# Opening, attention's entry and last stores of a graph, feed-forward and attention kernel reordered

### What is the reference?

```python
x = x + graph(ctx, layernorm(x), Wq, Wk, gamma)   # (1-g)*ln(x) + g*(A + A.T)/2, A: sigmoid(sim) of the top 30% of a row
# feed-forward on layernorm(x), activations in 8 bits per row, weights ternary by mean |w|
gate, up = bitlinear(xn, w_gate), bitlinear(xn, w_up)            # 512 -> 2048
x = x + bitlinear(fwht(silu(gate) * up), w_down)                 # Hadamard over 2048, then 2048 -> 512
x = x + attention(layernorm(x), ctx, ctx)                        # 32 query heads of 16, 8 key and value heads
# the last product: operands rounded to fp8 e4m3 with one scale each
x = x + bf16(fp8(layernorm(x)) @ fp8(weight).T * scales)
```

### Which lines change?

In the opening, the first four copies of the second weight go from VectorE to ScalarE, and all eight of the third weight to ScalarE (four before), in step 2 instead of step 1 and with two PSUM banks in turn instead of three. The pieces of `between` stand in other quarters on all engines; the additions of the second batch's graph rows stand behind the rounding of tile 0. The column sums of the third weight are taken in step 3, at quarter 1, and read by VectorE at quarter 2. The transposed sums of tile 0 have a buffer of their own, and tile 2 uses tile 0's inner buffer.

At the attention's entry, ScalarE scales the last tile's rows behind the first four exponentials, and TensorE transposes the tile before it at quarter 2 of step 1 instead of quarter 6. At the attention's end VectorE adds the last quotient itself. SyncE stores X of the first three batches during the attention. The last three tiles' products are added to X by VectorE in SBUF and stored plainly by SyncE; the last tile goes in two halves, and its transposition stands behind the product of the tile before it.

```diff
@@ -116,6 +116,7 @@
...
         m["ZR"] = w.take([P], parts=TB * G)
+        m["out"], m["x_out"] = out, stack.enter_context(nc.semaphore("x_stored"))
         m["ld"] = [stack.enter_context(nc.semaphore(f"stacks_loaded_{n}")) for n in range(4)]
@@ -163,6 +164,14 @@
...
                          .rearrange("(h r) s -> r h s", r=HD)).then_inc(m["ld"][d], 16)
+
+
+DIRECT = 3
+
+
+def store_rows(sp, m, i):
+
+    sp.dma_start(m["out"][i // TB, (i % TB) * P:(i % TB + 1) * P, :], m["X"][:, i, :]).then_inc(m["x_out"], 16)
@@ -210,7 +219,7 @@
...
-        return k < NW or k >= 2 * NW and k % 2 == 1
+        return k < NW + 4 or k >= 2 * NW
@@ -233,7 +242,11 @@
...
-        return HA if t == 0 else HB if t == 1 else H0[:, t % 2, :, :]
+        return HA if t in (0, 2) else HB if t == 1 else H0[:, t % 2, :, :]
+
+    def zt(t):
+
+        return Z0 if t == 0 else ZT
@@ -241,7 +254,7 @@
...
-        return ps[:, 4 + (k % 4 if k < 2 * NW else (k - 2 * NW) % 3), :]
+        return ps[:, 4 + k % (4 if k < 2 * NW else 2), :]
@@ -267,6 +280,7 @@
...
     YC, HQ = early.take([4, 512]), early.take([4, 512])
+    Z0 = HQ[:, 0:2, :].rearrange("p n (a b) -> p n a b", a=4)
     assert early.at <= a.at
@@ -451,6 +465,9 @@
...
                     load_stacks(sp, m, g // 2, b)
+                if head and g >= TB and b:
+                    sp.wait_ge(add_ok, KV * b)
+                    store_rows(sp, m, (b - 1) * TB + g - TB)
             units(sp, step)
@@ -548,32 +565,34 @@
...
             ternary(1, (2, 3))
+            evacuate(1, range(4))
             act.wait_ge(ab, 1)
-            magnitudes(2, (0,))
             deviations(0)
-            magnitudes(2, (1, 2, 3))
+            magnitudes(2, (0, 1))
...
                 if (i, c) == (0, 0):
+                    magnitudes(2, (2, 3))
+                elif (i, c) == (0, 1):
                     deviations(1)
+                elif (i, c) == (0, 2):
                     act.wait_ge(ws_ok, 3)
-                elif (i, c) == (0, 1):
-                    weight_rounded(2, (0, 1))
-                elif (i, c) == (0, 2):
+                    weight_rounded(2, (0,))
+                elif (i, c) == (0, 3):
+                    weight_rounded(2, (1,))
+                elif (i, c) == (1, 0):
                     weight_rounded(2, (2, 3))
-                elif (i, c) == (0, 3):
+                elif (i, c) == (1, 1):
                     weight_signs((0, 1))
-                elif (i, c) == (1, 0):
+                elif (i, c) == (1, 2):
                     weight_signs((2, 3))
-                elif (i, c) == (1, 1):
+                elif (i, c) == (1, 3):
                     deviations(2)
-                elif i == 1:
-                    evacuate(2, (2 * c - 3,))
-                    if c == 3:
-                        evacuate(2, (5, 7))
-                elif (i, c) == (2, 1):
-                    deviations(3)
+                elif i == 2:
+                    if c == 2:
+                        deviations(3)
+                    evacuate(2, (2 * c, 2 * c + 1))
@@ -609,7 +628,7 @@
...
                         act.wait_ge(zt_ps, 4 * (i - 2) + c + 1)
-                        act.activation(ZT[:, c % 2, :, :], TBk.rearrange("p (a b) -> p a b", a=4), ACT.Copy).then_inc(zt_ok, 1)
+                        act.activation(zt(i - 2)[:, c % 2, :, :], TBk.rearrange("p (a b) -> p a b", a=4), ACT.Copy).then_inc(zt_ok, 1)
                     if quant and c == 0:
@@ -635,7 +654,7 @@
...
                         act.activation(XNT, TC.rearrange("p (a b) -> p a b", a=KT), ACT.Copy).then_inc(nt_ok, 1)
-                    if i < 3:
+                    if i < 4:
                         between(i, c)
@@ -650,7 +669,7 @@
...
             act.activation(XNT, TC.rearrange("p (a b) -> p a b", a=KT), ACT.Copy).then_inc(nt_ok, 1)
-            normal(NT - 1)
+            squares(NT - 1)
@@ -659,6 +678,8 @@
...
                         act.activation(PT[:, g % 2 * TB + n // G, n % G, :], ST[:, BANKS[n], :], ACT.Exp, scale=HD ** -0.5).then_inc(e_ok, 1)
+                        if n == 3 and u == 2:
+                            scaled_rows(NT - 1)
                         if n == 11 and u == 2:
@@ -724,8 +745,8 @@
...
                         pe.wait_ge(tern, 4 * n + (2 + at // 2 if n < 2 else 4))
-                    if k >= 2 * NW + 3:
-                        evacuated(pe, k - 3)
+                    if k >= 2 * NW + 2:
+                        evacuated(pe, k - 2)
                     elif k >= 4:
@@ -782,11 +803,11 @@
...
             total(1)
-            graph(0, (0, 1))
+            graph(0)
             turned(1, range(4))
-            graph(0, (2, 3))
+            graph(1, (0,))
             turned(1, range(4, 8))
-            graph(1)
+            graph(1, (1, 2, 3))
             pe.wait_ge(late, 32)
@@ -842,11 +863,8 @@
...
                     ins.then_inc(xt_ps, 1)
-                if i == 0:
-                    total(2)
-                if i == 2:
-                    evacuated(pe, 2 * NW + 2)
-                    evacuated(pe, 2 * NW + 5)
+                if i == 3:
+                    evacuated(pe, 3 * NW - 1)
                 if trans:
@@ -878,24 +896,23 @@
...
                         for q in range(4):
-                            ins = pe.matmul(Y[:, c % 2, q * P:(q + 1) * P], ZT[:, c % 2, q, :], m["HAD"], start=True, stop=True)
+                            ins = pe.matmul(Y[:, c % 2, q * P:(q + 1) * P], zt(i - 2)[:, c % 2, q, :], m["HAD"], start=True, stop=True)
                         ins.then_inc(y_ps, 1)
...
                         rows(0, 0, 0, c)
-                    if i < 2:
-                        graph(2 + i, (c,))
-                    if i == 1 and c >= 2:
-                        turned(2, ((0, 1, 2), (3, 4))[c - 2])
-                if i == 1:
-                    turned(2, (5, 6, 7))
-                if i == 2:
-                    evacuated(pe, 3 * NW - 2)
-                    evacuated(pe, 3 * NW - 1)
-                    for q in range(IT):
-                        ins = pe.matmul(Dn, ONESB, m["WDT"][:, q, :], start=q == 0, stop=q == IT - 1)
-                    ins.then_inc(cs_ps, 1)
+                    if (i, c) == (0, 1):
+                        total(2)
+                    for t in {(0, 1): (8,), (0, 3): (9,), (1, 0): (10,), (1, 1): (11,), (1, 2): (12, 13), (1, 3): (14, 15)}.get((i, c), ()):
+                        graph(t // TB, (t % TB,))
+                    if i == 2:
+                        turned(2, (2 * c, 2 * c + 1))
+                    if (i, c) == (3, 1):
+                        evacuated(pe, 3 * NW - 2)
+                        for q in range(IT):
+                            ins = pe.matmul(Dn, ONESB, m["WDT"][:, q, :], start=q == 0, stop=q == IT - 1)
+                        ins.then_inc(cs_ps, 1)
             def scores(u, g, b, n):
@@ -965,8 +982,8 @@
...
                     product(NT - 1, range(4 * (c - 1), 4 * c))
-                elif c == 6:
-                    normal_turned(NT - 2)
+                    if c == 2:
+                        normal_turned(NT - 2)
@@ -1155,7 +1172,7 @@
...
                     parts(NT - 1)
-                if quot:
+                if quot and u < NG + 2:
                     pool.wait_ge(av_ok, u - 2)
@@ -1386,40 +1403,40 @@
...
-                if i == 0:
-                    if c == 0:
-                        weight_scale(2)
-                    else:
-                        add_rows((2 * TB + c - 1,))
-                    if c == 2:
-                        deviation(1)
-                elif i == 1:
-                    add_rows((2 * TB + 3 + c,))
-                    if c == 0:
-                        row_stats(2)
-                    if c == 2:
-                        deviation(2)
-                        evacuate(2, (0,))
-                    if c == 3:
-                        evacuate(2, (2,))
-                        add_rows((NT - 1,))
-                        evacuate(2, (4, 6))
-                elif c == 0:
+                if (i, c) == (0, 2):
+                    weight_scale(2)
+                    deviation(1)
+                elif (i, c) == (0, 3):
+                    add_rows((8,))
+                elif (i, c) == (1, 0):
+                    add_rows((9,))
+                elif (i, c) == (1, 1):
+                    add_rows((10,))
+                elif (i, c) == (1, 2):
+                    add_rows((11,))
+                    row_stats(2)
+                    add_rows((12,))
+                elif (i, c) == (1, 3):
+                    add_rows((13, 14, 15))
+                elif (i, c) == (2, 0):
+                    deviation(2)
                     row_stats(3)
-                elif c == 2:
+                elif (i, c) == (2, 3):
                     deviation(3)
-                elif c == 3:
                     settle(1, slice(TB, NT))
+                elif (i, c) == (3, 2):
+                    v.wait_ge(cs_ps, 1)
+                    v.tensor_copy(CSUM, Dn)
+                    v.drain()
```

(61 more changed lines are left out.)

### Where does the old version spend its time?

The page is one execution under the profiler, slowest core; times in us unless marked ns, Lnnn a source line. Parts: engine busy times, 40 slices in busy tenths (PEclk is TensorE's granted clock), DMA queues, the critical chain, the costliest instruction groups (busy, mean ns, idle before and its releaser), DMA issues. The chain is left out here.

```text
span 941.0 us, 14033 instructions
## 1 busy us (share of the span) xinstructions
PE 789.6 (84%) x4731; PEld 382.1 (41%) x4731; DVE 804.9 (86%) x1233; ACT 693.2 (74%) x1165; POOL 321.6 (34%) x514
## 2 busy tenths in 40 slices
PE   7303378879999999998878999999999999999754
PEld 3102254545666666666522333333333333322222
DVE  4899985999999999999675888898888888999785
ACT  3889968456878878877637777777787777777775
POOL 6153300011534334333334333333333333333324
PEclk9756588999999999999977999999999999999969
DMA  9505040000011011012931322333233222000078
GB/s 314 188 1 179 0 179 1 1 1 1 1 35 34 1 35 34 1 35 52 125 61 35 44 43 44 45 44 44 44 44 44 44 44 44 2 2 2 1 223 135
DMA packets 49527, 51.90 MB, mean 55 GB/s; under 512 B 7600, under 2 KB 38320, under 8 KB 48944
## 3 DMA queue, kind: packets, MB, share of 16 engines
q1 hardware_dynamic: 44080, 46.42, 21.4%
q0 software_dynamic: 5376, 4.59, 3.1%
HBM read 34.34 MB, written 16.25 MB: 54 GB/s over the span
## 5 line engine op out<-in xcount | busy, mean ns | idle before, releaser
L1518 DVE TENSOR_REDUCE mem<-ps 128x2 f32<-128x1024 f32 x256 | 305.7, 1222 | 57.1 <-PE ps L933 52.9
L661 ACT ACTIVATE mem<-ps 128x512 f32<-128x512 f32 x512 | 281.1, 612 | 90.5 <-PE ps L912 87.4
L912 PE MATMUL ps<-mem 99*128 99x512 bf16 x512 | 180.4, 387 | 8.6 <-ACT mem L661 4.6
L933 PE MATMUL ps<-mem 96*128 96x512 bf16 x512 | 156.2, 386 | 4.6 <-DVE mem L1518 4.3
L953 PE MATMUL ps<-mem 128*32 128x512 f32 x1024 | 136.2, 605 | 0.0
L912 PEld LDWEIGHTS ps<-mem 99*128 99x128 bf16 x512 | 48.8, 97 | 175.1 <-ACT mem L661 115.6
L1431 DVE TENSOR_TENSOR mem<-mem 128x1024 f32<-128x1024 f32 x64 | 78.0, 1219 | 0.4
L1432 DVE TENSOR_TENSOR mem<-mem 128x1024 f32<-128x1024 f32 x64 | 78.0, 1219 | 0.0
L881 PE MATMUL ps<-mem 128*128 128x128 f32 x512 | 71.2, 282 | 4.3 <-ACT mem L612 4.3
L870 PE MATMUL ps<-mem 128*128 128x512 bf16 x256 | 67.3, 386 | 4.9 <-DVE mem L1496 4.8
L865 PE MATMUL ps<-mem 128*128 128x512 bf16 x256 | 66.6, 383 | 5.7 <-ACT mem L607 5.7
(11 more groups left out here) (231 smaller groups left out, 1358.2 us busy)
## 6 DMA issues: line engine op xcount, KB each, us to landing
mem<-q_parts SPq DMA_DIRECT2D x96, 128.0 KB, 4.0
q_parts<-mem SPq DMA_DIRECT2D x24, 256.0 KB, 3.0
mem<-in_x SPq DMA_DIRECT2D x4, 1024.0 KB, 11.5
mem<-in_L_ffn_w_gate SPq DMA_DIRECT2D x4, 1024.0 KB, 14.4
mem<-in_L_ffn_w_up SPq DMA_DIRECT2D x4, 1024.0 KB, 6.7
mem<-in_L_ffn_w_down SPq DMA_DIRECT2D x4, 1024.0 KB, 6.8
out<-mem SPq DMA_DIRECT2D x16, 256.0 KB, 3.3
out<-mem POOLq DMA_DIRECT2D x16, 256.0 KB, 3.9
```

The costliest lines, as they stand in the source:

```text
L661: act.activation(PT[:, g % 2 * TB + n // G, n % G, :], ST[:, BANKS[n], :], ACT.Exp, scale=HD ** -0.5).then_inc(e_ok, 1)
L912: pe.matmul(ST[:, BANKS[n], :], KS[0:ROWS, d, k, t * P:(t + 1) * P], QS[0:ROWS, d, G * k + j, :], start=True, stop=True).then_inc(st_ps, 1)
L933: ins = pe.matmul(SM[half(u, c)][:, h, :], QS[0:KROWS, d, G * k + 2 * (c % 2) + h, t * P:(t + 1) * P], KS[0:KROWS, d, k, :], start=True, s ...
L1518: v.tensor_reduce(MX[:, g % 2, 2 * (c % 2):2 * (c % 2) + 2, c // 2:c // 2 + 1], SM[half(u, c)], AX.X, ALU.max, negate=True).then_inc(mx_ok, 1)
```

### How long did it take before?

| | value |
|---|---|
| three timed runs | 943.03, 943.87, 943.83 us; median 943.83 |
| profiled execution | 942.81 us, span 941.0 us |
| TensorE busy | 789.6 us (84%), mean granted clock 0.933 |
| VectorE busy | 804.9 us (86%) |
| ScalarE busy | 693.2 us (74%) |
| GpSimd busy | 321.6 us (34%) |
| DMA | 51.90 MB, 55 GB/s over the span |

### Did it help?

The edit saved 1.3% of the run time.

The changed kernel takes 931.18 us (median of four runs, 930.68 to 932.22) where the kernel before takes 943.85 us beside it (943.03 to 943.98). The ratio is 0.9869, with a 95% interval of 0.9852 to 0.9886. The profiled execution took 930.68 us with a span of 928.9 us, 12.1 us less than before.

A forecast was written before the change was run, and what follows sets the result against it. Serial waits in three places were taken to act: the opening (VectorE), the attention's entry and the end. Savings of 7.5 + 4 + 0.4 + 2 = 13.9 us gave 930 us, range 924.5 to 936.5.

The forecast's parts named there:

- the opening: Feed-forward part's opening: shortening VectorE's serial preparation and later work there saves 7.5 us.
- the last quotient: Attention's end: VectorE instead of GpSimd makes the last addition, 0.72 us before, saving about 0.4 us with the handover.
- the last stores: Kernel's end: halves that VectorE adds and SyncE stores land about 2 us sooner than the last accumulating stores.
- Of its two parts the first: Opening, tile 0: four weight copies leave VectorE, four row additions go behind the rounding; start about 5 us sooner.
- The second part: Opening, later tiles: four later weight copies leave VectorE, nearly saturated from the second tile on, saving 2.5 us more.
- The entry: Attention's entry: ScalarE's 4.75 us wait for GpSimd's root no longer holds up every exponential; saves 4 us.
- Letting four exponentials go first: Attention's entry: four exponentials precede the last tile's scaling; one of two reasons for the 4 us, no separate size.
- the earlier transposition: Attention's entry: transposing the tile before the last earlier brings GpSimd's root forward; part of the 4 us, no separate size.
- the early stores of X: During the attention: these stores lie in stages whose queues are nearly empty; no time counted for them.
- The forecast way to a slower kernel: Opening: ScalarE's eight copies and two banks delay gates over 8 us beyond VectorE's saving; about 947 us, slower chance 0.05.
- Its other half: Attention: in the same slower case of about 947 us, the stores there delay the shifts; no separate size.

### Why the prediction of 930 us was right in the sum, and where its terms missed

The prediction was 930 us, from 13.9 us in four terms; the time is 931.18 us, 12.7 us less than before beside it (12.1 us in the profiled spans). It was the sum of independent leads, each kept to the end, and that was right: with the opening alone undone the kernel took 936.3 us, with the attention's entry alone undone 934.2 us, and with all products added in DRAM again 935.6 us, against 930.9 to 931.2 us. The kernel before took 943.85 us beside the first result and 942.3 us beside these three, so by ratios they cost 5.1 to 5.8, 4.1 to 4.8 and 4.6 to 5.4 us. That the sum came so close is in part luck: the opening was put 3.0 us too high and the last stores 1.3 us too low. The main cause of the gain is that three serial waits were shortened where the pipelines start and end: 4.2 to 4.5 us in the opening, 4.2 us at the attention's entry, 3.3 us at the last stores, with 0.3 to 0.4 us from the last quotient, by the landmarks of the two traces.

The opening was put at 7.5 us and gave 4.5 us at the first update of X. Of its two parts the first held: the first tile starts 5.4 us sooner (130.9 us, not 136.3 us), for the forecast 5 us, as four copies of 0.6 us left VectorE and four additions went behind the rounding. The second part missed altogether: four later copies off VectorE were counted as 2.5 us, on the claim that VectorE is nearly saturated from the second tile on. That was so in the kernel before and no longer in the changed one. VectorE's waits in the two kernels, from its first multiply (Silu of the gate times up) of step 1, the second tile's, to its first update of X, before and after the change (engine, line, what it waited for: us in all, times, longest us):

```profile
DVE mem L1496 <- PE ps L870: 3.5, 2, 2.8
DVE mem L1209 <- PE ps L739: 0.8, 1, 0.8
```

```profile
DVE mem L1508 <- ACT mem L640: 4.5, 3, 3.2
DVE mem L1508 <- PE ps L888: 3.7, 2, 3.5
DVE mem L1369 <- PE ps L771: 1.6, 1, 1.6
```

In that stretch VectorE was busy for 62.4 of 67.6 us before and for 61.0 of 73.4 us after the change: 1.4 us less work, 7.2 us more idle time. Two things took the place of its own work. ScalarE's busy time from 118 us to the first update rose from 67.9 to 74.9 us, with the eight copies that it took over, and all eight of the third weight now stand in step 2 behind its other pieces; VectorE waited up to 3.2 us for a Silu there. And TensorE's 3.62 us of column sums stand in the middle of step 3, where they had stood at the end of step 2; VectorE waited 3.5 us for the up product behind them:

```profile
192.58 0.69 DVE L1508 TENSOR_TENSOR mem<-mem,ps 128x512 f32<-128x512 f32 x1 [3.24 <-ACT mem L640]
...
207.27 3.62 PE L914 MATMUL ps<-mem 128*128 128x512 bf16 x16
...
212.03 1.03 PE L888 MATMUL ps<-mem 128*128 128x512 bf16 x4
...
213.16 0.69 DVE L1508 TENSOR_TENSOR mem<-mem,ps 128x512 f32<-128x512 f32 x1 [3.50 <-PE ps L888]
```

The lead, 12.8 us at the first multiply of step 2 (174.3 us, not 187.1 us), was 4.5 us at the first update, at the end of step 3; part of it had only been work put off to these two steps, in which VectorE was busy for 41.0 us and before for 38.9 us. Moving the column sums into an idle gap of TensorE shortened step 3 to 12.0 us, from 14.6 and 13.3 us, but that kernel, at 931.6 and 931.8 us in two measurements, was not faster than the changed kernel's 930.9 us. So the waits are shown, and what their removal would be worth at the end is not settled; nor was either part of the opening undone alone.

The entry was put at 4 us and gave 4.2 us, but only one of the two reasons holds. Letting four exponentials go first is the gain: they started 3.3 us after the last tile's update and not 8.8 us, and TensorE's idle 3.89 us were gone. With the later transposition in both kernels, the way from that update to the last reciprocal took 401.7 us with the scaling first and 396.3 us with the four exponentials first. The prediction also had the earlier transposition of the tile before bring GpSimd's root forward. It did, by 3 us, and it gained nothing: with that transposition put back alone, the rows were scaled at 490.1 us, not 490.2 us, and the kernel took 929.6 us, no more than with it. The step failed because, once four exponentials stand first, ScalarE gets to the scaling only at about 490 us. Without the earlier transposition it waited 0.69 us for the root, but its fourth exponential had come 0.9 us sooner. Against those 396.3 us stand 397.5 to 398.2 us in the seven traces with the earlier transposition, so that this part may have cost some 1.4 us; the timed runs of the two kernels overlap (929.01 to 931.3 and 930.61 to 931.86 us).

ScalarE's one load of a function table at the entry, 1.28 us, stayed one load ahead of the exponentials, and the scaling of rows among them caused no other. By the Trainium skill, page "ScalarE: Activation LUTs", section "What ACT_TABLE_LOAD costs", a load takes about 1283 ns whichever set is loaded; the trace agrees with 1283 ns. The same section adds about 1380 ns of drain for a switch; in this trace the load starts 0.09 us behind the row before it, and the exponential 0.01 us behind the load, which leaves no room for it.

The last quotient was put at 0.4 us and gave 0.3 to 0.4 us: VectorE's addition took 0.42 us, GpSimd's had taken 0.72 us.

The last stores were put at 2 us and gave 3.3 us; the mechanism was right and the term too small. From the end of the last rounding to the end of the last issue it took 4.1 us before and 3.7 us after. The rest, 2.9 us, is behind the issue: the span ended 4.9 us after the last accumulating DMA was issued, and 2.0 us after the last plain store. With all products added in DRAM again it ended 4.7 us after the last issue. The median from issue to landing in the last 5 us, before and after the change:

```profile
out<-mem POOLq DMA_DIRECT2D x1, 256.0 KB, 3.9
```

```profile
out<-mem SPq DMA_DIRECT2D x2, 256.0 KB, 2.6
out<-mem SPq DMA_DIRECT2D x2, 128.0 KB, 2.1
```

At the same 256 KB the plain store landed 1.3 us sooner than the accumulating one, and the halves of 128 KB another 0.5 us sooner, by one or two DMAs each; no run has plain stores without the halves. The prediction's 2 us stood there without a working. By the Trainium skill, page "DMA: Bandwidth & Descriptors", sections "Specifications" and "SWDGE vs HWDGE vs iDMA", a DMA that GpSimd issues is described by software and has its first byte after about 1 us, one from SyncE after about 0.6 us. The traces agree in direction, and their 3.9 against 2.1 us, which hold the size and the addition too, are larger. That the early stores of X cost nothing in the attention was right: from the feed-forward part's last update to the last reciprocal it took 397.7 to 397.8 us with them and 397.7 us without. They earn nothing in the last block either, by one trace without them (47.2 us from the last reciprocal to the end, 47.2 to 47.3 us with them). That kernel took 932.6 us, 1.7 us more with overlapping runs, and in its trace the delay stood already at the first update of X.

The forecast way to a slower kernel, ScalarE's eight copies and the two banks holding back the gates by over 8 us, appeared in part: VectorE's waits for ScalarE, 4.5 us in all, are in the trace, but the opening as a whole still gained. Its other half, stores in the attention that delay the shifts, did not come, by the same 397.7 us.

### What carries over to other kernels?

Where a pipeline fills, find the serial chain that its first stage waits for, and move behind it all that it does not need; that lead is kept as long as no later stage is short of it. Do not count work taken off a busy engine in full: check which other engine takes it, and whether it stands ahead of something that the first engine waits for. At the very end of a kernel the price of a store is the time from its issue to the end of the span, so add the last tiles in SBUF and store them plainly, and leave accumulating DMAs to tiles whose landing nobody awaits.

### What did the runs show of the hardware?

The same instructions did not take the same time in the opening. In the six traces that have the changed kernel's opening and differ only behind it, or not at all, the first update of X came at 224.0, 224.3, 224.5, 224.6, 226.1 and 226.7 us. The slow one of 226.7 us, then the fast one of 224.5 us, in step 0 (us; busy time and instructions of PE, PEld, DVE, ACT and POOL; granted clock; DMA share and GB/s):

```profile
138.00:140.00 2.00, 1.37 (x4) 0.54 (x5) 0.57 (x1) 1.90 (x4) 0.00 (x0) 0.65 0.00 0
140.00:142.00 2.00, 2.00 (x6) 1.33 (x5) 1.11 (x2) 2.00 (x4) 0.00 (x0) 0.50 0.02 4
```

```profile
138.00:140.00 2.00, 2.00 (x10) 1.14 (x10) 0.87 (x2) 1.90 (x5) 0.00 (x0) 1.00 0.02 4
140.00:142.00 2.00, 2.00 (x15) 1.32 (x14) 0.25 (x1) 1.54 (x4) 0.00 (x0) 1.00 0.00 0
```

In the slow one TensorE, idle for 1.81 us from 136 to 138 us, was granted 0.65 and then 0.50 of its clock, the level of 1.2 GHz; in the fast one it had 1.00 there, and 0.50 already from 134 to 136 us, when its products were not yet awaited. Idle time alone does not tell the two apart: the trace of 224.3 us has TensorE idle for 1.75 us from 136 to 138 us, and a clock of 1.00 throughout from 132 to 144 us. The two traces above lie 2.2 us apart at the first update, as much as a part of this change, so a small part is better judged by landmarks of the traces than by medians alone.

Whether this is chance of one execution or stays with a kernel is not shown. The five timed runs of the kernel with the 226.1 us, all products added in DRAM again, lie within 0.9 us of each other, and the kernel with the moved column sums lost 1.9 and 3.1 us at this place in both of its traces.
